# Moving a shared feed-forward network out of two sequence loops, and a final sum in 4 KB runs

### What is the reference?

```python
x = x + attn_a(layernorm(x))
x = x + ffn(layernorm(x))
x = x + attn_b(layernorm(x))
x = x + ffn(layernorm(x))

def ffn(x):                                   # 2048 tokens x 256
    scores = sigmoid(x @ gate_w)              # 64 experts
    ids, w = grouped_topk(scores + bias)      # 6 per token
    y = routed(x, ids, w)                     # each expert: 256 -> 96 -> 256, at most CAP tokens
    shared = silu(x @ ws_gate) * (x @ ws_up) @ ws_down   # 256 -> 96 -> 256
    return y + shared
```

### What was edited?

In the loops, the prep of a sequence keeps only the router (64 columns in place of 256 in its matmul). The residual alone is stored to the first accumulator. The turned, unscaled rows `zT` (512 KB) of the first three sequences go out to DRAM and come back into `wregion` once its mixer weights are no longer needed. Between loop and experts the shared network runs for all four sequences: gate and up on TensorE, their scaling on ScalarE, the product on GpSimd, transposes, the down matmuls, and ScalarE's copy to `sh_out`, which is stored to the first rows of the second accumulator; those rows are no longer zeroed. The eight last pairs of weights are loaded behind these stores, and `w3` behind the streamed pairs. The final sum maps four consecutive rows to a partition, in loads, sum and store, and its loads are issued from two queues.

```diff
+        take = carve(lasts)                 # shares the space of wgu_last, wdn_last
+        sh_gate = take(SEQS, SUB, F)
+        sh_prod = take(SEQS, SUB, F)
+        sh_out = take(SEQS, SUB, D)
+        sh_hT = take(2, T)
...
+        def run_rows(dram, at, tiles):
+            return dram[at:at + tiles * P, :].rearrange("(p s) d -> p s d", s=tiles)
+        def z_turned(b):
+            return zT[:] if b == SEQS - 1 else wregion[:, b * KB * T:(b + 1) * KB * T].rearrange("p (k t) -> p k t", k=KB)
...
             def store_base(b, p, layer):
-                sp.wait_ge(S["yb_ready"], p + 1)
-                sp.dma_start(seq_rows(acc[layer][0], b), ybase[:]).then_inc(S["yb_stored"], 16)
+                sp.wait_ge(S["y_raw"], p * 2 + 2)
+                sp.dma_start(seq_rows(acc[layer][0], b), ybuf[:]).then_inc(S["yb_stored"], 16)
...
             def store_last(layer):
-                store_rows(SEQS - 1, SEQS * (layer + 1) - 1)
-                load_last(layer, range(LAST_EARLY))
-                store_base(SEQS - 1, SEQS * (layer + 1) - 1, layer)
-                load_last(layer, range(LAST_EARLY, RING))
+                store_base(SEQS - 1, SEQS * (layer + 1) - 1, layer)
+                load_first(layer)
+                store_rows(SEQS - 1, SEQS * (layer + 1) - 1)
+                for b in range(SEQS):
+                    sp.wait_ge(S["sh_out_ready"], SEQS * layer + b + 1)
+                    sp.dma_start(seq_rows(acc[layer][1], b), sh_out[:, b]).then_inc(S["sh_stored"], 16)
+                sp.wait_ge(S["sh_stored"], 16 * SEQS * (layer + 1))
+                load_last(layer, range(RING))
...
-            sp.wait_ge(S["kv_done"], 2 * SEQS)
-            sp.dma_start(wregion[:], w3).then_inc(S["w3_loaded"], 16)
-            load_first(0)
+            sp.wait_ge(S["cr_done"], SEQS)
+            load_turned(0)
             store_last(0)
             stream_pairs(0)
+            sp.dma_start(wregion[:], w3).then_inc(S["w3_loaded"], 16)
...
# GpSimd, ahead of the gathers
+                pool.wait_ge(S["taken"], SEQS * (layer + 1))
+                for b in range(SEQS):
+                    pool.wait_ge(S["sh_up_ready"], SEQS * layer + b + 1)
+                    pool.tensor_tensor(sh_prod[:, b], sh_prod[:, b], sh_gate[:, b], ALU.mult).then_inc(S["sh_prod_ready"], 1)
...
# TensorE, ahead of the transposes of the choice, for b = 0, 1, 2 (b = 3 behind them)
+            def shared_gate_up(layer, b):
+                for s in range(SUB):
+                    for kb in range(KB):
+                        last = pe.matmul(bank[:, SH_GU[b] + s // 2, s % 2 * 2 * F:(s % 2 + 1) * 2 * F],
+                                         z_turned(b)[:, kb, s * P:(s + 1) * P], wz_s[:, kb, E:WZ],
+                                         start=(kb == 0), stop=(kb == KB - 1))
...
             def experts(layer):
+                shared_gate_up(layer, 3)
+                for stage, b in ((shared_turn, 0), (shared_turn, 1), (shared_down, 0), (shared_turn, 2), (shared_down, 1)):
+                    stage(layer, b)
+                pe.wait_ge(S["sh_up_ready"], SEQS * (layer + 1))
                 pe.wait_ge(S["spread_ready"], layer + 1)
                 pe.matmul(bank[:, TOK_BANK, 0:PAIRS], spread[:], pairsel_s[:], start=True, stop=True).then_inc(S["tok_done"], 1)
-                prep_turn_hidden(SEQS * (layer + 1), layer)
-                prep_down(SEQS * (layer + 1), layer)
+                shared_turn(layer, 3)
+                shared_down(layer, 2)
+                shared_down(layer, 3)
                 pe.wait_ge(S["idx_ready"], layer + 1)
-                pe.wait_ge(S["yb_ready"], SEQS * (layer + 1))
+                pe.wait_ge(S["sh_out_ready"], SEQS * (layer + 1))
...
# ScalarE, per sequence: 4 Silu and 4 scaled copies of 128x96 (shared_in), a copy of 96x512 (shared_hidden),
# a copy of 128x1024 (shared_rows); the loop loses gate_in and hidden_in
# VectorE: prep_hidden (4 of 128x96) and prep_base (128x1024) are gone from loop and chain
...
# final sum, for r in (0, 1) on SyncE's queue and r in (2, 3) on ScalarE's
-                    sp.dma_start(rep_all[:, b, r], seq_rows(acc[1][r // 2], b, REP * (r % 2))).then_inc(fin_loaded[b], 16)
+                    queue.dma_start(rep_all[:, b, r], run_rows(acc[1][r // 2], REP * (r % 2) + b * T, SUB))
```

More of the change, by code:

```diff
@@ L146, in build @@
         wgu_first = take(FIRST, 2 * KB * 2 * F)
+        wdn_first = take(FIRST, 2 * D)
+        lasts = take(RING * (2 * KB * 2 * F + 2 * D))
+        take = carve(lasts)
         wgu_last = take(RING, 2 * KB * 2 * F)
-        wdn_first = take(FIRST, 2 * D)
         wdn_last = take(RING, 2 * D)
+        take = carve(lasts)
+        sh_gate = take(SEQS, SUB, F)
+        sh_prod = take(SEQS, SUB, F)
+        sh_out = take(SEQS, SUB, D)
+        sh_hT = take(2, T)
         take = carve(arena)
@@ L165, in build @@
         scale_z = sb("scale_z", [P, SUB])
+        scale_all = sb("scale_all", [P, SEQS * SUB])
         scale_y = sb("scale_y", [P, SUB])
@@ L226, in build @@
         N_EARLY, N_CONST, N_W1 = 3, 10, 4
-        T3, GATED, TURNED, DOWN, CHOICE = (2, 0), (0, 6), (2, 6), (2, 6), (3, 3)
+        T3, ROUTER, CHOICE = (2, 0), (0, 6), (3, 3)
+        SH_GU, SH_TURNED, SH_DOWN = (4, 1, 6, 4), (6, 7, 6, 7), (0, 2, 0, 2)
         KEY_BANKS = (6, 4, 6, 4)
@@ L238, in seq_rows, with last_loads @@
             return dram[bass.ds(b * T + base, T), :].rearrange("(s p) d -> p s d", p=P)
+        def run_rows(dram, at, tiles):
+            return dram[at:at + tiles * P, :].rearrange("(p s) d -> p s d", s=tiles)
+        def last_loads(queue, replicas):
+            for k in range(RING):
+                queue.wait_ge(scattered[k], 16 * TURNS * 2)
+            for b in range(SEQS - 1):
+                for r in replicas:
+                    queue.dma_start(rep_all[:, b, r], run_rows(acc[1][r // 2], REP * (r % 2) + b * T, SUB))\
+                         .then_inc(fin_loaded[b], 16)
+            for half in range(2):
+                two = slice(2 * half, 2 * half + 2)
+                for r in replicas:
+                    queue.dma_start(rep_all[:, SEQS - 1, r, two],
+                                    run_rows(acc[1][r // 2], REP * (r % 2) + (2 * SEQS - 2 + half) * 2 * P, 2))\
+                         .then_inc(half_loaded[half][r], 16)
+        def z_turned(b):
+            return zT[:] if b == SEQS - 1 else wregion[:, b * KB * T:(b + 1) * KB * T].rearrange("p (k t) -> p k t", k=KB)
         def half_rows(dram, i, base=0):
@@ L285, in store_base, with store_turned, load_turned @@
             def store_base(b, p, layer):
-                sp.wait_ge(S["yb_ready"], p + 1)
-                sp.dma_start(seq_rows(acc[layer][0], b), ybase[:]).then_inc(S["yb_stored"], 16)
+                sp.wait_ge(S["y_raw"], p * 2 + 2)
+                sp.dma_start(seq_rows(acc[layer][0], b), ybuf[:]).then_inc(S["yb_stored"], 16)
+            def store_turned(b, p):
+                sp.wait_ge(S["zT_ready"], p * 2 + 2)
+                sp.dma_start(zturned[bass.ds(b, 1)].rearrange("a p n -> p (a n)"), zT[:]).then_inc(S["zt_stored"], 16)
+            def load_turned(layer):
+                sp.wait_ge(S["zt_stored"], 16 * (SEQS - 1) * (layer + 1) + 16)
+                for b in range(SEQS - 1):
+                    sp.dma_start(z_turned(b), zturned[b]).then_inc(S["zt_loaded"], 16)
             def store_rows(b, p):
@@ L354, in _ @@
             store_prep(SEQS - 2, 2 * SEQS - 2, 1)
-            load_first(1)
+            sp.wait_ge(S["g_done"], SUB * SEQS)
+            load_turned(1)
             store_last(1)
             stream_pairs(1)
-            scatters_over(1)
-            for b in range(SEQS - 1):
-                for r in range(4):
-                    sp.dma_start(rep_all[:, b, r], seq_rows(acc[1][r // 2], b, REP * (r % 2))).then_inc(fin_loaded[b], 16)
[L363 to L367, removed]
+            last_loads(sp, (0, 1))
             for b in range(SEQS - 1):
                 sp.wait_ge(S["fin_ready"], b + 1)
-                sp.dma_start(seq_rows(out, b), rep_all[:, b, 0]).then_inc(S["fin_stored"], 16)
+                sp.dma_start(run_rows(out, b * T, SUB), rep_all[:, b, 0]).then_inc(S["fin_stored"], 16)
             for half in range(2):
                 sp.wait_ge(S["fin_ready"], SEQS + half)
-                sp.dma_start(half_rows(out, 2 * SEQS - 2 + half), rep_all[:, SEQS - 1, 0, 2 * half:2 * half + 2])\
+                sp.dma_start(run_rows(out, (2 * SEQS - 2 + half) * 2 * P, 2), rep_all[:, SEQS - 1, 0, 2 * half:2 * half + 2])\
                   .then_inc(S["fin_stored"], 16)
@@ L458, in experts @@
                 pool.wait_ge(S["yb_stored"], 16 * SEQS * (layer + 1) + 16)
+                pool.wait_ge(S["sh_stored"], 16 * SEQS * (layer + 1))
                 pool.wait_ge(S["zeroed"], 64)
@@ L502, in turned_in @@
             def turned_in(p, phase):
+                act.wait_ge(S["zt_stored"], p * 16 - 16 * phase)
+                act.sem_inc(S["gated"], 1)
```

(135 more changed lines are left out.)

35 lines of the change are left out of this document (13 added, 22 removed).

### Where does the old version spend its time?

How to read it: one execution, slowest core, us unless ns; L and a number is a source line. 1 busy time by engine, 2 the same in 40 slices (tenths; PEclk the granted TensorE clock), 3 DMA queues, 4 the chain that set the end, 5 groups by cost and what they waited for, 6 DMA issues and landing times.

```text
span 836.4 us, 10688 instructions
## 1 busy us (share of the span) xinstructions
PE 640.2 (77%) x3060; PEld 398.5 (48%) x3060; DVE 495.2 (59%) x1501; ACT 265.5 (32%) x537; POOL 238.3 (28%) x182
## 2 busy tenths in 40 slices
PE   2699999999992589963798998989996508899500
PEld 1346756657581334431355675666575404444200
DVE  5444888788687543333746558868747883334316
ACT  1445254362423132220142453452352302223200
POOL 0102002003001367774313201301201105778720
PEclk9979999999997596698799999999977956757955
DMA  9995000010019878645870004000000455794469
GB/s 304 378 334 165 2 25 31 0 57 1 1 58 346 250 190 220 129 61 83 257 227 0 1 27 132 0 25 32 0 26 33 141 167 150 185 231 77 60 186 337
DMA packets 73115, 103.03 MB, mean 123 GB/s; under 512 B 7000, under 2 KB 56647, under 8 KB 72688
## 3 DMA queue, kind: packets, MB, share of 16 engines
q1 hardware_dynamic: 61808, 90.21, 33.8%
q0 software_dynamic: 11264, 12.31, 9.9%
HBM read 74.21 MB, written 32.51 MB: 128 GB/s over the span
## 4 chain that ended last, share of the span: by engine, by line
PE 45%; DVE 22%; DMA 10%; issue 8%; DVEq 7%; POOL 3%; ACT 2%; SPq 1%; POOLq 0%; ACTq 0%
PE bank L733 12%; PE bank L725 9%; PE bank L891 6%; DMA acc<-arena,dst_ring 6%; PE bank L865 4%; PE bank L1006 3%; DVE firsts L1178 3%; PE bank L881 2%; DVEq L1182 2%; PE bank L854 2%; DMA arena<-zrows,src_ring 2%; DMA arena<-acc 2%; POOL arena L424 2%; PE bank L980 1%; POOL acc L430 1%
## 5 line engine op out<-in xcount | busy, mean ns | idle before, releaser
L733 PE MATMUL bank<-wregion,arena 128*128 128x256 f32 x512 | 114.8, 382 | 2.8 <-DVE arena L1280 2.7
L725 PE MATMUL bank<-arena,wregion 128*128 128x512 f32 x224 | 104.3, 620 | 10.4 <-DVE arena L1084 5.8
L733 PEld LDWEIGHTS bank<-wregion,arena 128*128 128x128 f32 x512 | 97.3, 192 | 20.2 <-DVE arena L1280 4.0
L430 POOL DMA_INDIRECT acc<-arena,dst_ring x64 | 95.2, 1488 | 32.5 <-issue 19.8
L1379 DVE SCALAR_TENSOR_TENSOR arena<-arena,bank 64x96 f32<-64x96 f32 x128 | 40.1, 313 | 101.4 <-ACT arena L607 100.4
L891 PE MATMUL bank<-wregion,arena 128*128 128x512 f32 x192 | 89.5, 617 | 6.0 <-ACT arena L621 6.0
L424 POOL DMA_INDIRECT arena<-zrows,src_ring x64 | 64.4, 1007 | 85.4 <-issue 83.2
L725 PEld LDWEIGHTS bank<-arena,wregion 128*128 128x128 f32 x224 | 43.4, 199 | 62.6 <-issue 49.2
L891 PEld LDWEIGHTS bank<-wregion,arena 128*128 128x128 f32 x192 | 37.0, 197 | 49.3 <-issue 44.4
L483 POOL TENSOR_TENSOR arena<-arena 128x512 f32<-128x512 f32 x16 | 20.9, 1305 | 135.6 <-ACT arena L683 135.6
L602 ACT ACTIVATE arena<-bank 128x256 f32<-128x256 f32 x64 | 24.6, 384 | 85.4 <-PE bank L854 85.3
(11 more groups left out here) (180 smaller groups left out, 1066.6 us busy)
## 6 DMA issues: line engine op xcount, KB each, us to landing
wgu_ring<-w_gu SPq DMA_DIRECT2D x38, 384.0 KB, 4.8
arena<-acc SPq DMA_DIRECT2D x24, 512.0 KB, 7.3
arena<-w_gu SPq DMA_DIRECT2D x26, 384.0 KB, 6.9
acc<-zero SPq DMA_DIRECT2D x2, 4352.0 KB, 23.4
wdn_ring<-w_down SPq DMA_DIRECT2D x38, 192.0 KB, 5.7
zrows<-zW SPq DMA_DIRECT2D x8, 640.0 KB, 3.4
arena<-w_down SPq DMA_DIRECT2D x26, 192.0 KB, 7.6
acc<-zero SPq DMA_DIRECT2D x2, 2304.0 KB, 16.8
```

Of the source, the lines that this page charges most:

```text
L430: pool.indirect_dma_start(a[:, :], bass.IndirectOffsetOnAxis(ap=dst_ring[0:USED, k:k + 1], axis=0), slot_out[0:USED, k, :], None, bounds_c ...
L725: last = pe.matmul(bank[:, dst + m, :], w[:, kb, at + m * P:at + (m + 1) * P], src[:, kb, :], start=(kb == 0), stop=(kb == KB - 1))
L733: last = pe.matmul(bank[:, dst + s // 2, (s % 2) * D:(s % 2 + 1) * D], lhs(s, kb), w[:, kb, :], start=(kb == 0), stop=(kb == blocks_in - 1))
```

### How fast was the old version?

| | |
|---|---|
| median of 3 runs | 833.11 us (832.01 to 833.13) |
| the profiled execution itself | 838.24 us |
| its span | 836.4 us |
| TensorE busy | 640.2 us, 77% |
| VectorE busy | 495.2 us, 59% |
| ScalarE busy | 265.5 us, 32% |
| GpSimd busy | 238.3 us, 28% |
| mean granted TensorE clock | 0.855 of full speed |

### What happened to the run time?

The edit cost 1.5% of the run time.

The changed kernel takes 846.95 us (median of 4 runs, 845.04 to 848.87) against 833.12 us before (832.01 to 833.13). The recorded ratio is 1.0151, 95% interval 1.0113 to 1.0189; the quotient of the two medians is 1.0166. It is slower, clear of the noise though by less than 2%, and outside the predicted range of 801 to 829 us.

What follows compares the result with a forecast made beforehand. It took TensorE to set the pace in both loops and DMA to bound the final loads. From 833 us, 20 off for loops, 3 added for late loads and 2 off for the final sum gave 814 us, range 801 to 829.

Steps and rivals of the forecast that it cites:

- I allow 3 us in all: Expert stages: five more pairs of last weights and w3 loading while gathers and scatters run cost 3 us together.
- 20 us from the loops: Both loops: TensorE sets the pace, so work removed from six sequences saves 23 us, taken as 20 us.
- 3.9 us for each of six sequences: Both loops: TensorE time saved per sequence by dropping transposes and down matmuls and narrowing gate, up and router; 23 us together.
- within 2 us: Entries to the experts: each stays within 2 us of before if the clock stays high, the shared network mostly hidden.
- the 2 us forecast: Final sum: its loads are bound by DMA, and longer runs may give back 2 us.
- The case that the prediction made against itself, 838 us: Whole kernel: half clock in shared work, w3 slowing gathers 5 us, loops giving only 15; about 838 us; slower had chance 0.08.
- The main term of that case: Between loop and experts: TensorE at half clock through shared work delays choice and token list 8 to 10 us per layer.

### Why was the prediction wrong?

**The main cause.** The kernel became slower because two groups of weight loads, 4 MB of retention weights and the expert weights of five of the eight last pairs (2.9 MB a layer), were moved into the expert stages, as their space was now in use by the shared network between loop and experts. There they share the DMA engines with the small indexed gathers and scatters on which the stage hangs. With these loads moved and nothing else changed, the kernel before went from 835.22 to 854.03 us. With both loads early again, the changed kernel went from 846.95 us to a median of 831.16 us over six runs from 825.12 to 841.58 (ratio to the kernel before 0.9893 in place of 1.0151).

**The step that failed most: "I allow 3 us in all" for the late loads.** The expert stages grew by 15.9 and 6.8 us, 22.7 us together. The 4 MB load placed ahead of the experts took 9.9 us off the first stage, at 2.3 us more in the entry; five last pairs placed early took 5.6 and 5.1 us off the two, at 1.8 and 1.4 us more in the entries. That is 20.6 of the 22.7 us, each from a single profile. The prediction had the mechanism, loads beside gathers and scatters, but gave no working for its 3 us. The DMA share of the stage before, 0.66, looks like room for more bytes, but the stage is a chain of transfers. One gather behind the 4 MB load took 15.6 us, where the longest before had been 7.7, and TensorE stood idle for it for 11.2 us; the first scatters behind the last pairs took 8.5 and 8.7 us, where the longest had been 6.9; and GpSimd waited 24.4 us for scatters over the first stage in place of 5.4. The Trainium skill, "DMA: Bandwidth & Descriptors", section "Queues, rings and completion order", says that each DMA engine takes turns between the queues that have work. The trace fits in that a gather issued behind a 4 MB load is stretched, to 15.6 us; it does not show in what shares the engines divide their time.

**The second step that failed: 20 us from the loops.** The prediction took TensorE's busy time as the pace, 3.9 us for each of six sequences, and allowed only 3 us for work that had filled waits. The loops gave 3.5 and 2.8 us. That was wrong in two ways.

- The router's narrower matmul (1.73 us in place of 3.45 in the second loop) sat ahead of a wait for VectorE. In the first loop the longest of these waits grew from 1.1 to 2.9 us, 8.4 us over three steps in place of 3.0, and nothing was gained by it.
- The granted clock was lower: 0.96 in place of 1.00 over the first loop, behind the longer waits, and 0.89 in place of 0.92 over the second. So TensorE's busy time fell only from 149.2 to 142.0 us and from 230.5 to 227.2 us, where three sequences in each should have taken off 11.7. An estimate from these clocks: 0.04 of 153 us and 0.03 of 262 us, some 6 and 8 us, of the 8.2 and 8.9 us by which the two loops missed the 11.7. With the router's matmul at 256 columns again, useless work, the clock stayed at 1.00 and the first loop ended 6.6 us earlier, at 241.4 us, which is 10.1 us earlier than in the kernel before. The Trainium skill, "TensorE: Matmul & The Clock Gate", section "What's actually happening", says that "the default state is throttled, and activity releases the throttle"; the first loop agrees, with 1.00 where the wait was 1.2 us and 0.96 where it was 2.9 us. The kernel with the wide router as a whole took 846.94 us, so the loop's gain was lost again behind it. Its second loop had the wide router too and took 264.0 us at a clock of 0.90, so the narrow router alone is not what held that loop; what did is open.

**What was right.** The shared network of four sequences did hide between loop and experts: the entries took 31.8 and 37.3 us in place of 35.2 and 40.2, 3.4 and 2.9 us better where no change, "within 2 us", was forecast, with TensorE at a clock of 0.95 and 0.91 where it had been at 0.62 and 0.61. The final sum with 4 KB runs gained 2.4 us of the 2 us forecast (352 GB/s in place of 326); loads from two queues came with it, and the two were not separated. The case that the prediction made against itself, 838 us, named a late 4 MB load that slows gathers, for 5 us; it cost twice that. It also had the loops give only 15 us, and they gave 6.3. The main term of that case, a half-speed clock in the entry, did not occur, so it came within 9 us of the measured time for reasons that were in part not its own.

The terms by the two profiles are -6.3 for loops, -6.3 for entries, +22.7 for experts and -2.4 for the final sum, 7.7 us in all; the forecast had -20, 0, +3 and -2. The medians are 13.8 us apart, and the profiled execution before was 5.1 us above its median, so some 6 us of the slowdown are in no term of this sum.

### What carries over to other kernels?

When work moves to where the engines idle, look at what its buffers push away. Here the compute fitted and the loads that lost their place cost more than the move gained. A stage whose chain is small indexed transfers had little room for bulk loads here, though its DMA share averaged 0.66: price such a load by the longest gather and scatter it may stretch, and try it ahead of that chain, where it cost 2 us in place of 10.

Before counting a shorter matmul as a gain, look at what it waits for next. Ahead of a wait for VectorE it gained nothing, and the longer idle time went along with a lower clock.

### What did the runs show of the hardware that was not expected?

- One load of 4 MB issued beside the gathers stretched a single gather to 15.6 us (13.7 us in the kernel before with the loads moved, 15.0 us with the last pairs early); with the load ahead of the experts the longest was 7.5 us.
- More columns in the router's matmul, useless work for TensorE, made the first loop shorter: with 256 columns 140.8 us of busy time in 146.4 us at clock 1.00, against 142.0 us in 153.0 us at 0.96 with 64.
- The clock of the expert stage differs from kernel to kernel with the same work on TensorE: 0.82 in the kernel before, 0.79 in the changed one, 0.73 with the wide router and 0.67 with the loads moved alone, all in the first stage, and 0.71 to 0.84 in the second. The stage with the highest clock, 0.84, still took 111.4 us, against 106.7 us at 0.71 before, so a higher clock alone does not shorten it.
